# Rows without a loop, one wait of ScalarE moved, and the o gate in one matmul

### What is the reference?

```python
x = x + conv3x3(layernorm_c(x)) * layer_factor           # B 32, C 64, 16x16 pixels
t = to_tokens(x)                                         # 256 tokens per image
t = t + ffn(layernorm_t(t))
def step(carry, xs):                                     # ffn: 256 steps, one after the other
    h, c = carry
    i_t = sigmoid(xi_t + h @ V_i)
    g_t = tanh(xg_t + h @ V_c)
    o_t = sigmoid(xo_t + h @ V_o)
    c_new = h * c + i_t * g_t
    h_new = o_t * tanh(c_new)
    return (h_new, c_new), h_new
```

### What was edited?

Every loop over rows becomes Python's, so each engine's instructions stand one after the other for all 16 rows; row numbers are then constants, and the conditions on them are written accordingly. In `step` on TensorE the o gate has one tile of 128 columns rather than four of 32. In `step` on ScalarE the wait on `hc_ready` stands behind the sigmoid of i rather than ahead of it. One cut for each kind of change:

```diff
-            row(0, 0)
-            with pe.Fori(0, HH // 2 - 1) as i:
-                row(2 * i + 1, 1)
-                row(2 * i + 2, 0)
+            for r in range(HH - 1):
+                row(r, r % 2)
...
                 for gate, ready in ((I, zi_ready), (G, zg_ready), (O, zo_ready)):
                     z = z_of(gate, parity, slice(w * HB, (w + 1) * HB))
-                    for q in range(0, P, COL_TILE):
+                    tile = P if gate == O else COL_TILE
+                    for q in range(0, P, tile):
                         last = nc.tensor.matmul(
-                            z[q : q + COL_TILE], v_sb[:, gate, q : q + COL_TILE],
+                            z[q : q + tile], v_sb[:, gate, q : q + tile],
                             hist[:, slot, :], start=False, stop=True, skip_group_check=True,
                         )
                     last.then_inc(ready, 1)
...
-                act.wait_ge(hc_ready, n)
                 act.wait_ge(zi_ready, n)
                 nc.scalar.activation(ih[:, :, 0], z_of(I, parity, cols), ACT.Sigmoid)
+                act.wait_ge(hc_ready, n)
                 act.wait_ge(zg_ready, n)
                 nc.scalar.activation(zero_g_pairs[:, :, 1], z_of(G, parity, cols), ACT.Tanh).then_inc(ig_ready, 1)
...
-            row(0, 0)
-            with act.Fori(0, HH // 2 - 1) as i:
-                row(2 * i + 1, 1)
-                row(2 * i + 2, 0)
+            for r in range(HH - 1):
+                row(r, r % 2)
```

More of the change, by code:

```diff
@@ L142, in ln1_bank @@
         def ln1_bank(k, odd):
-            return i_ps[1] if isinstance(k, int) and k == 2 else o_ps[odd]
+            return i_ps[1] if k == 2 else o_ps[odd]
         def tc_of(odd):
@@ L232, in store @@
                     ).then_inc(out_stored, 16)
-            with sp.Fori(0, OUT_PAIRS) as i:
+            for i in range(OUT_PAIRS):
                 sp.wait_ge(sum_done, 2 * i + 2)
-                store(bass.ds(2 * i * WW, 2 * WW), slice(0, 2))
+                store(slice(2 * i * WW, 2 * (i + 1) * WW), slice(0, 2))
             sp.wait_ge(sum_done, HH - 1)
@@ L270, in add_h @@
                 gp.wait_ge(h_ready, WW * r + steps)
-                if parity == 0 and not (isinstance(r, int) and r == 0):
+                if parity == 0 and r > 0:
                     gp.wait_ge(out_stored, 16 * r)
@@ L303, in row @@
                 rstd_t(r + 1)
-            row(1, 1)
-            with gp.Fori(0, HH // 2 - 2) as i:
-                row(2 * i + 2, 0)
-                row(2 * i + 3, 1)
-            row(HH - 2, 0)
+            for r in range(1, HH - 1):
+                row(r, r % 2)
             add_h(HH - 2, 0)
@@ L316, in center_x @@
             def center_x(k, odd):
-                if isinstance(k, int):
+                if k in (0, HEAD):
                     pe.wait_ge(x_head_in if k < HEAD else x_tail_in, 16 * X_DMAS)
[L321 to L324, removed]
+                if k >= 2:
+                    pe.wait_ge(xn_done, HALVES * (k - 1 if k == 2 else k))
                 nc.tensor.matmul(
                     ln1_bank(k, odd)[:, NEAR], center_mat[:],
-                    x_sb[:, :, bass.ds(k, 1), :].rearrange("p b r w -> p b (r w)"), start=True, stop=True,
+                    x_sb[:, :, k : k + 1, :].rearrange("p b r w -> p b (r w)"), start=True, stop=True,
                 ).then_inc(xc_ready, 1)
@@ L360, in taps @@
                     pe.wait_ge(xn_done, HALVES * (k + 1))
-                    if not (isinstance(k, int) and k == 0):
+                    if k > 0:
                         pe.wait_ge(tok_done, PARTS * k)
@@ L369, in taps @@
                         conv_ps, w_taps[:, tap, :],
-                        xn[:, bass.ds(k + dy, 1), :, dx : dx + WW].rearrange("p r b w -> p (r b) w"),
+                        xn[:, k + dy : k + dy + 1, :, dx : dx + WW].rearrange("p r b w -> p (r b) w"),
                         start=(tap == 0), stop=(tap == TAPS - 1), skip_group_check=True,
@@ L419, in step @@
             def step(r, parity, w):
-                if not (isinstance(r, int) and r == 0 and w == 0):
+                if r + w > 0:
                     pe.wait_ge(h_ready, WW * r + w)
@@ L659, in normalise_x @@
                 nc.vector.tensor_tensor(
-                    xn[:, bass.ds(k + 1, 1), images, 1 : 1 + WW].rearrange("p r b w -> p (r b) w"),
+                    xn[:, k + 1 : k + 2, images, 1 : 1 + WW].rearrange("p r b w -> p (r b) w"),
                     ln1_bank(k, odd)[:, FAR].rearrange("p (b w) -> p b w", w=WW)[:, images],
@@ L669, in residual @@
                     dve.wait_ge(conv_ready, k + 1)
-                    if isinstance(k, int):
+                    if k in (0, HEAD):
                         dve.wait_ge(xb_ready, 1 if k < HEAD else 2)
-                    if not (isinstance(k, int) and k < 2):
+                    if k >= 2:
                         dve.wait_ge(sum_done, k - 1)
@@ L678, in residual @@
                     conv_ps.rearrange("p (b w) -> p b w", w=WW)[:, images], lf_col[:, 0:1],
-                    xb_sb[:, images, bass.ds(k, 1), :].rearrange("p b r w -> p (b r) w"), ALU.mult, ALU.add,
+                    xb_sb[:, images, k : k + 1, :].rearrange("p b r w -> p (b r) w"), ALU.mult, ALU.add,
                 ).then_inc(tok_done, 1)
```

### What does the profiler show before the change?

One profiled execution on the slowest core, in us unless ns is written; L12 is line 12 of the kernel. 1 busy time (PEld: TensorE's weight loads), 2 busy tenths in 40 slices (PEclk: granted clock), 3 DMA queues, 4 the chain that ended last, 5 costly groups with the idle time before them and its releaser, 6 DMA issues.

```text
span 422.6 us, 19390 instructions
## 1 busy us (share of the span) xinstructions
PE 380.9 (90%) x7738; PEld 266.7 (63%) x7738; DVE 190.8 (45%) x927; ACT 164.1 (39%) x1132; POOL 53.8 (13%) x70
## 2 busy tenths in 40 slices
PE   7979999997999979999699979999799997999985
PEld 6856666664766647666466656667466664766663
DVE  4143454453445434454355534454354543455442
ACT  2203444443435324353344423344344533444332
POOL 4410010110001001020101100010010101010000
PEclk9889999999699977999899995999899998999999
DMA  6800000100001000010001000010000100010101
GB/s 160 168 1 2 4 3 4 29 2 6 2 3 28 3 3 3 3 26 3 5 3 28 2 5 2 3 28 3 3 3 3 28 3 3 3 28 2 16 3 14
DMA packets 25340, 6.75 MB, mean 16 GB/s; under 512 B 22800, under 2 KB 24992, under 8 KB 25264
## 3 DMA queue, kind: packets, MB, share of 16 engines
q1 hardware_dynamic: 22496, 5.00, 6.7%
q10 hardware_dynamic: 2384, 0.39, 0.5%
q0 software_dynamic: 384, 0.16, 0.3%
HBM read 3.46 MB, written 3.21 MB: 16 GB/s over the span
## 4 chain that ended last, share of the span: by engine, by line
PE 73%; ACT 7%; DVE 7%; issue 7%; DMA 3%; POOL 1%; ACTq 0%
PE conv_ps L368 19%; PE i_ps L427 13%; PE i_ps L436 7%; DVE cell_ps L700 4%; PE conv_ps L436 3%; PE o_ps L427 3%; PE g_ps L427 3%; DVE hist L709 3%; ACT ih L563 3%; PE o_ps L325 3%; ACT cell_ps L569 3%; PE o_ps L336 2%; PE i_ps L413 2%; PE g_ps L413 2%; PE o_ps L406 2%
## 5 line engine op out<-in xcount | busy, mean ns | idle before, releaser
L700 DVE TENSOR_TENSOR_SCAN cell_ps<-cell_ps,ih 128x32 f32<-128x32 f32 x256 | 59.2, 231 | 133.7 <-ACT cell_ps L565 127.7
L563 ACT ACTIVATE ih<-i_ps 128x16 f32<-128x16 f32 x256 | 47.4, 185 | 176.3 <-PE i_ps L427 176.3
L427 PEld LDWEIGHTS i_ps<-hist,v_sb 128*32 128x32 f32 x2048 | 41.1, 110 | 105.4 <-DVE hist L709 79.8
L427 PE MATMUL i_ps<-hist,v_sb 128*32 128x16 f32 x2048 | 66.3, 195 | 30.7 <-issue 17.1
L368 PE MATMUL conv_ps<-xn,w_taps 128*128 (+1 forms) x306 | 92.0, 413 | 0.1
L709 DVE TENSOR_TENSOR hist<-cell_ps,o_sb 128x16 f32<-128x16 f32 x256 | 44.8, 175 | 60.1 <-ACT cell_ps L569 60.1
L569 ACT ACTIVATE cell_ps<-cell_ps 128x16 f32<-128x16 f32 x256 | 43.0, 168 | 50.5 <-DVE cell_ps L700 50.4
L427 PE MATMUL g_ps<-hist,v_sb 128*32 128x16 f32 x2048 | 61.0, 185 | 0.0
L427 PE MATMUL o_ps<-hist,v_sb 128*32 128x16 f32 x2048 | 61.0, 185 | 0.0
L368 PEld LDWEIGHTS conv_ps<-xn,w_taps 128*128 128x128 f32 x306 | 51.4, 191 | 9.0 <-issue 3.1
L567 ACT ACTIVATE o_sb<-o_ps 128x16 f32<-128x16 f32 x256 | 55.2, 216 | 0.2
(11 more groups left out here) (91 smaller groups left out, 308.4 us busy)
## 6 DMA issues: line engine op xcount, KB each, us to landing
out<-out_sb SPq DMA_DIRECT2D x14, 128.0 KB, 2.8
x_sb<-in_x SPq DMA_DIRECT2D x2, 832.0 KB, 8.9
pool_rows<-in_L_conv_shared_weight SPq DMA_DIRECT2D x1, 1088.0 KB, 5.8
x_sb<-in_x ACTq DMA_DIRECT2D x2, 192.0 KB, 6.9
out<-out_sb SPq DMA_DIRECT2D x4, 64.0 KB, 2.7
w_rows<-pool_rows POOLq DMA_DIRECT2D x3, 20.0 KB, 2.9
w_rows<-pool_rows SPq DMA_DIRECT2D x3, 20.0 KB, 2.8
bias_col<-in_L_conv_bias ACTq DMA_DIRECT2D x2, 0.2 KB, 3.2
```

The source lines that it names most:

```text
L427: last = nc.tensor.matmul(z[q : q + COL_TILE], v_sb[:, gate, q : q + COL_TILE], hist[:, slot, :], start=False, stop=True, skip_group_check ...
L563: nc.scalar.activation(ih[:, :, 0], z_of(I, parity, cols), ACT.Sigmoid)
L700: nc.vector.tensor_tensor_scan(state, zero_g, ih[:].rearrange("p b e -> p (b e)"), 0.0, ALU.mult, ALU.add).then_inc(c_ready, 1)
```

### How fast was the old version?

| what | before |
|---|---|
| time, median of 3 runs | 427.09 us (425.34 to 428.08) |
| profiled execution | 424.48 us |
| its span | 422.6 us |
| TensorE busy / weight load busy | 380.9 us (90%) / 266.7 us (63%) |
| VectorE busy / ScalarE busy | 190.8 us (45%) / 164.1 us (39%) |
| mean granted TensorE clock | 0.948 |

### What happened to the run time?

Slower: a run takes 0.9% more time than it did.

The kernel after takes 427.71 us (median of 20 runs, 425.42 to 431.97), the kernel before 425.25 us in the same comparison (20 runs): a ratio of 1.009, 95% interval 1.0056 to 1.0124. It is 0.9% slower. The ratios here compare fast runs alone, which leaves out those more than 1.5% above the fastest of the same kernel. The profiled execution took 425.51 us, its span 423.7 us.

A forecast was written before the change was run, and what follows sets the result against it. The prediction took the 256-step recurrence as the bound, with TensorE full to a step's length in 180 steps. The sum was 427.1 - 24 + 22, about 425 us, eight times in ten between 410 and 437 us.

The forecast's parts named there:

- 24 us gained: At the six returns of the loop: 16.4 us of TensorE idle time and 7.6 us of low-clock steps removed by straight code.
- 22 us lost: Wide o gate where TensorE is full: 12 steps in each of 15 rows, 180 times 0.12 us.
- so I take 0.12 us more: Wide o gate, each full step: two passes need 0.20 to 0.27 us, part a width switch already paid behind o.
- The count of twelve full steps in fifteen rows: Steps where TensorE is full and the wide o gate counts: 12 in each of 15 rows, 180 in all.
- the claim that they have no slack: In full steps, gates 0.31 us plus two taps 1.06 us make 1.37 us on TensorE, a step's length.
- The returns: Six loop returns on TensorE: 17.1 us idle, 16.4 us of it gained, plus 1.26 us each for slow steps.
- The window it took for the slow stretch: First two steps after a return: granted clock 0.58, 4.02 us against 2.76 us, another 1.26 us.
- the two parts: Straight code, 24 us gained at the loop's returns, and the wide o gate, 22 us lost in full steps, summed.
- The moved wait: ScalarE's wait for h*c, moved from ahead of i to ahead of g: should do nothing, may cost 1 us.
- the reason given: For ScalarE's wait: h*c is done before the i product, and g comes after it, so moving it does nothing.
- The 1 us allowed for it: Possible cost of an extra wait ahead of g on ScalarE: 1 us over the light steps.

### Why was the prediction wrong?

The prediction was 425 us from 427.1 us before, slightly faster, as the sum of 24 us gained and 22 us lost. Measured were 427.71 us against 425.25 us, 0.9% slower. Both terms came out larger, near 28 and 30 us. That the total still lies within 3 us of the forecast is luck as far as these two misses offset each other; the forecast of a gain failed because the loss was undersized by more.

**The main cause.** The time after is above the time before because one 128-column matmul for the o gate takes more of TensorE's time than four of 32 columns, in twelve of sixteen steps in which TensorE has nothing to spare. With the o gate alone put back into narrow tiles, and all else as in the kernel after, the kernel took 396.77 us: the wide gate costs 30.9 us. Straight code alone gains 27.7 us (397.13 us against 424.81 us), so the two together end 0.9% above the start.

**The failed step: "so I take 0.12 us more" for each wide gate.** The prediction held that two wide passes need 0.20 to 0.27 us in place of 0.06 us, and that part of this is a change of tile width which the work behind o pays already. The kind of cost was right, and its size was not: it took too much off for the change of width. That change is paid once a step in both kernels, behind o in the one and ahead of o in the other, so it cancels. What is left is the time of o's own loads, 0.22 us in place of 0.06 us. In the chain, o's piece grew from 0.06 to 0.33 us, as it now holds both the change of width and the two loads, and the work behind o became 0.10 us shorter. The net is 0.16 to 0.17 us in eleven full steps, and 0.26 us in step 8, where the work behind has 64-column tiles and a second change of width comes up. That is 2.01 us a row and 30 us over 15 rows; the prediction had 22 us. The count of twelve full steps in fifteen rows held, and so did the claim that they have no slack: with the wide gate in the four other steps alone the kernel took 396.56 us, against 396.77 us without any.

Why the narrow gate is cheap: a gate in four narrow tiles takes 0.06 us of weight loading. A gate in one wide tile takes 0.22 us, read in a kernel with all three gates wide, where no width changes around it. By the Trainium skill's page "TensorE: Matmul & The Clock Gate", section "LDWEIGHTS (loading the stationary operand)", a load takes about its number of columns over 1.2, in ns, by which we estimate 107 ns for 128 columns; the trace agrees, with 0.22 us for the two passes of one fp32 matmul. The Trainium skill's page "TensorEngine Tiling (Array Packing)", section "Key Properties", says that different tiles can load and multiply in parallel and that a change of the tiling mode drains the engine; the trace agrees with the first, with 0.06 us for a gate in four tiles, and fits the second, with 0.13 us more at a change from 32 columns and 0.11 us between 64 and 128; it does not show the drain itself.

**The returns were mis-sized the other way, by less.** The prediction gave a return 16.4 / 6 us of idle time and 1.26 us of steps at a low clock, 4.0 us together and 24 us for six. The rows around the six returns were 27.7 us over undisturbed ones, 4.6 us each: 2.5 us in the step at the return and 2.1 us in the slow steps behind it, where the prediction had 1.26 us. The window it took for the slow stretch was that of a mild one: after three other returns steps of 2.39 us stand among the first three of the row.

**The sum took the two parts as independent, and they are not.** This did not change the predicted total, but it would mislead whoever takes the change apart. In the loop kernel with only the o gate made wide, the returns cost nothing any more: 428.17 us, where adding 30 us would give 455 us. What decides, as far as these runs go, is the size of TensorE's loop body. By a count of the source a row has 472 pairs of weight load and matmul with the narrow o and 376 with the wide one; instruction packets suggest 64 bytes an instruction (0.98 MB for the 2 x 7,738 of the straight narrow code, 0.79 MB for the 2 x 6,202 of the wide one). An estimate of a two-row body, waits not counted, is then 121 KB narrow and 96 KB wide. The loop with the narrow gate drew 70 packets, ten more than the same rows in straight code, and stalled at six of six returns; the one with the wide gate drew 13 and never stalled. When that one got four rows a round (about 193 KB) it drew 53 packets, stalled at both returns, and took 448.8 us in the fastest of four runs. The Trainium skill's page "Advanced Engine Details and Errata", section "ISA Cache", gives 128 KB for TensorE, in lines of 16 KB; packets of 16 KB agree with the trace (1.15 MB in 70), and no run here measures the size itself beyond the two bodies on either side of it. By the estimate the narrow body, 121 KB, is under 128 KB, and it was fetched again all the same; what of the 128 KB a loop can use stays open.

So the change removes the returns twice: the wide gate makes the loop fit, and the straight code makes fitting needless. With the wide gate the straight code gains nothing that one run shows (428.17 us in the loop, 427.71 us straight); with the narrow one it gains all of its 27.7 us. With TensorE's loop alone written out, the loops of the other engines kept, the kernel took 397.62 us, so nothing of it comes from ScalarE, VectorE or GpSimd.

**The moved wait did nothing that shows, as predicted,** though the reason given was only half of it. Straight code with the wait in the old place and in the new took 397.13 and 396.77 us. No wait of ScalarE was ended by h*c. Sigmoid(i) starts about 0.06 us earlier with the wait behind it, and tanh(g) ends 0.65 us after the first weight load of i in both orders, so the scan behind it has nothing to gain. The 1 us allowed for it is not seen: undisturbed rows are 22.25 and 22.24 us.

### What carries over to other kernels?

Fewer and larger instructions are not cheaper where the weights are loaded for 16 columns of data: there the load is the price, and tiles that load side by side beat one wide tile (0.06 us against 0.22 us in this kernel), as long as the change of width is paid only once a step. When an engine is full to the length of the recurrence, price every change to it in each full step, including what the next instruction's shape makes of it. And look at a loop's size before judging it: the same return costs nothing, 4.6 us or 11 us, depending on whether the body is fetched again and on how long and how full the stretch at a low clock behind it is.

### What did the runs show of the hardware that was not expected?

- A loop body that is not fetched again returns without a visible gap (1.37 us for the step at the return), and one that is fetched again costs 2.4 to 3.1 us of idle time on TensorE and then a stretch at a granted clock of 0.50.
- The granted clock fell to 0.50 without any idle time. With all three gates wide, TensorE was 99% busy by the page and its clock was 0.50 from 46 us to the end; the kernel took 794.77 us, nearly twice the kernel after. With one wide gate the mean granted clock was 0.991 in the traced run of the kernel after. Over its 20 runs, nine had 0.979 to 0.982 and took 428.33 to 431.97 us, and eleven had 0.985 to 0.991 and took 425.42 to 427.86 us. In the loop with the wide gate two stretches of full work fell to 0.50, at 1.57 us each. The runs don't settle what in the mix of loads and matmuls makes the difference; busy time in the trace doesn't predict it.
- Two prices of different kinds gave the same step: o in one tile of 128 columns (one change of width, 0.21 us of loads) and in two of 64 (two changes, 0.11 us of loads) both made a full step 1.53 us. Only the step with 64-column work behind it, 1.79 us against 1.58 us, told them apart.
